# Moving a transpose between two halves of the last window products, and small steps in the build-up of a fused convolution and expert kernel

## The chip, the cores and the metric

One Trainium2 chip, all 8 of its cores; each core works on one image of the batch of eight, and nothing is exchanged between them. The metric is the device time of the slowest core in microseconds (us). Names of engines in the rows: PE is TensorE (matmul and transpose), PEld its weight load, DVE VectorE, ACT ScalarE, POOL GpSimd, SP SyncE. L12 is line 12 of the kernel before.

## What is computed

For each image, 64 channels on 16 by 16 positions:

```
x = x + deform_conv(layernorm_over_channels(x))      # 3x3, 8 groups of channels, 9 taps
t = tokens(x)                                        # 256 tokens of 64
t = t + experts(layernorm(t))                        # 16 experts, hidden 128, top 2 of 16

deform_conv: off, attn = conv3x3(x)                  # 144 and 72 channels
  attn = softmax over the 9 taps (per group)
  samp = bilinear sample of x at base + off          # per group, tap, position
  out  = sum over groups, taps of samp * attn * w_out, + b_out
experts: p = softmax(y @ gate_w + gate_b), top 2, renormalised
  h = silu(y @ w1[e]) * (y @ w2[e]);  out = sum_e p_e * (h @ w3[e])
```

## The kernel before

The 256 tokens of an image are two tiles of 128 (j = 0 and 1). The bilinear sample is made by matrix products: for each unit (one tap of one tile, 18 units, u = 0 to 17) a weight array of 8 channel groups by 4 rows by 16 columns per token is built as row factors times column factors (`build_weights`, L292), transposed on TensorE, copied out of PSUM by ScalarE (the evacuation), and multiplied with windows of the image (`window_products`, L1028). Five windows of rows are multiplied for each token, and VectorE then picks the right one (`pick`, L577).

Two units make one group, n = 0 to 8. Groups 0 and 1 are built by VectorE, groups 2 to 8 by GpSimd. Group 0 is built in two halves, one unit each, group 1 in one instruction. Groups 0 and 1 are transposed unit by unit (`transposes`, L996, evacuated by `evacuate`, L821), the later ones as whole groups in halves of the tokens (`split_transposes`, L1009, evacuated by `evacuate_group`, L814). The column factors are made by a subtraction (`col_distances`, GpSimd, L366), an absolute value (`abs_columns`, ScalarE, L848) and a hat function (`hat_columns`, ScalarE, L856), part by part; the row factors by `rows` on VectorE, `row_weights` on ScalarE (L803, L805) and `row_weights` on VectorE (L530). The softmax steps on VectorE are `soft(j, step)`: "amax" (L543), "ash" (the difference from the maximum, L546), "asum", "arec", "ashare"; its exponential is on ScalarE (L796).

Each engine works through a list that is written out by hand, strictly in order, and waits at each instruction for semaphores. TensorE's order is: products of group n-1, transposes of group n+1 and so on. After the products of group 5 it transposes the picked samples of tile 0 (`tail_transposes`, `tail_last`), after those of group 6 it makes the output of tile 0's convolution (`tail_conv`, L1061). VectorE then has five steps for tile 0 (`residual_norm(0, step)`): "x1" adds the input (L602), "stats" (L606), "moments" (L609), "eps" (L612), then GpSimd takes the power -0.5 (L388), and "y" normalises (L616). TensorE transposes y (`y_transpose(0)`, L1067), ScalarE copies it out (`y_first(0)`, L837), and the gate (L1073) and the expert products (`hidden(q)`, L1091, `expert_out(q)`, L1106) follow. `hidden(0)` also waits for the pick of group 7, whose PSUM bank it overwrites.

What hands over from VectorE to the others in the picks is three semaphores and a fourth: `s_pairs` (first select, L585), `s_upper` (second select, L589), `s_lower` (copy, L591), `s_pick` (last select, L594); the last select waits for both of the ones before it. The products of group n wait for `s_pick` of group n-2.

Of the kernel before, what the change touches and what calls it, by code (L numbers as in the profile page):

```python
# [26 lines left out]
G, CG, KK = 8, 8, 9  # L27
# [70 lines left out]
def block_kernel(nc, x_tokens, w_pos, w_xl, positions, small, w_out, gate, gate_bias, w1, w2, w3, out):  # L98
    with ExitStack() as ctx:
# [359 lines left out]
        def _(dve):  # L459
# [114 lines left out]

            past = beyond[:].rearrange("p j s v -> p (j s) v").bitcast(U32)

            def pick(n):  # L577

                bank = MM_BANK + 2 * (n % 2)
                slots = banks[:, bank:bank + 2, :].rearrange("p u (g x) -> p (u g) x", x=SLOT)  # L580
                of = slots[:, :, 0:CW].rearrange("p s (c v) -> p s c v", v=WINS)
                picked = samp[:, 2 * n:2 * n + 2].rearrange("p u g c -> p (u g) c")
# [8 lines left out]
                nc.vector.tensor_copy(picked, of[:, :, :, 0]).then_inc(s_lower, 1)  # L591
                dve.wait_ge(s_upper, n + 1)
                dve.wait_ge(s_lower, n + 1)
                nc.vector.copy_predicated(picked, past[:, ours, 1].unsqueeze(2).broadcast_to([P, 2 * G, CG]),  # L594
                                          of[:, :, :, 2]).then_inc(s_pick, 1)

            def residual_norm(j, step):

# [61 lines left out]
            rows("b", "beyond")  # L660
            first_columns()
            soft(0, "amax")
            rows("b", "count")
            soft(0, "ash")
            rows("b", "trow")
            row_weights(0)
            build(0, (0,))
# [7 lines left out]
            row_weights(2)  # L675
            soft(1, "ash")
            rows("c", "count")
            build(1, group_units(1))
            rows("c", "trow")
            soft(1, "asum")  # L680
            rows("c", "drow")
# [1 line left out]
            soft(1, "ashare")  # L683
            pick(0)
            row_weights(3)
            for n in range(1, 7):
                pick(n)
            for step in ("x1", "stats", "moments", "eps", "y"):
                residual_norm(0, step)
            pick(7)  # L690
            pick(8)
# [85 lines left out]
        def _(act):  # L777
# [106 lines left out]
            exponentials(1)  # L884
            abs_columns(0, 2)
            hat_columns(0, 2)
            abs_columns(1, 0)
            evacuate(2)
            evacuate(3)
            row_weights("c")  # L890
            hat_columns(1, 0)
            for n in range(1, GROUPS):
# [34 lines left out]
        def _(pe):  # L927
# [57 lines left out]

            def transposes(u):
                n = u // 2
                pe.wait_ge(s_wgt[n], 2 if u == 1 else 1)
# [24 lines left out]
            def window_products(n):  # L1013
# [8 lines left out]
                for u in group_units(n):  # L1022
                    pe.wait_ge(s_ev, u + 1 if n < SPLIT_GROUP else 2 * n + 2)
                    bank = MM_BANK + 2 * (n % 2) + u % 2
                    for a in range(PAIRS):
                        slots = banks[:, bank, 2 * SLOT * a:2 * SLOT * (a + 1)].rearrange("p (e x) -> p e x", e=2)
                        for half in HALVES:
                            last = nc.tensor.matmul(slots[half, :, 0:CW], wgt_t[:, u % EVAC_BUFS, a, half], win[:, a],  # L1028
                                                    start=True, stop=True)
                    last.then_inc(s_mm, 1)  # L1030

            def tail_transposes(j):

# [80 lines left out]
            for n in range(GROUPS):  # L1114
# [11 lines left out]
                    tail_last(0)  # L1126
                if n == 6:
                    tail_conv(0)
                if n == 8:
                    y_transpose(0)  # L1130
            gate_logits(0)
            for q in range(len(EXPERT_STEPS)):
                hidden(q)
# [68 lines left out]
```

## Time and profile before

| what | value |
|---|---|
| median of 3 runs | 55.85 us (55.6 to 57.56) |
| the profiled execution | 55.94 us |
| its span, first to last instruction, slowest core (core 6) | 54.0 us |
| spans of the eight cores | 53.5 to 54.0 us |
| granted TensorE clock, mean of each core | 0.986 to 1.000 |
| TensorE busy from 19 to 25 us, and from 25 to 30 us | 5.90 and 4.88 us |
| GpSimd busy from 14 to 19 us, and from 19 to 25 us | 5.00 and 6.00 us |
| ScalarE busy from 14 to 19 us | 4.76 us |
| mean of one evacuation (L814) | 591 ns |

The execution's own time lies 1.94 us above its span. A row of the timeline gives the start in us, the length in us, the engine, the line, the operation and its tiles, and how many instructions were merged (x16); the text in brackets is the idle time of the engine before it and who ended that. The length of merged instructions runs from the first start to the last end.

### The profile page before, as it was taken

What the parts mean: (1) busy time and instruction counts of PE and PEld (TensorE: products, weight loads), DVE (VectorE), ACT (ScalarE), POOL (GpSimd) and SP (SyncE); (2) the same over time, 40 slices, a digit from 0 to 9 for tenths busy, and PEclk for the clock granted to TensorE, in tenths of its full rate; (3) what the DMA queues carried; (4) which work ended last, traced back from release to release, by engine and by line L of the source; (5) the groups of instructions that cost most, each with busy time, mean ns of one, the idle gap of its engine ahead of it and who ended that gap; (6) DMA issues with size and microseconds to landing.
All of it is one profiled execution on the core that took longest, in us unless ns stands there. A gap on an engine that the chain in (4) does not pass through costs nothing.

```text
span 54.0 us, 2155 instructions; the slowest of 8 cores (53.5 to 54.0 us)
## 1 busy us (share of the span) xinstructions
PE 47.2 (87%) x861; PEld 40.5 (75%) x861; DVE 38.4 (71%) x141; ACT 30.4 (56%) x65; POOL 28.0 (52%) x44
## 2 busy tenths in 40 slices
PE   2999999998885989998999999799999999999500
PEld 1767699985664888897889987797988988878300
DVE  3872659799996383585480858869978789979750
ACT  0660956799999939994848070979042343142200
POOL 5830001974899999999993030030040690487300
PEclk9999999999999999999999999999999999999999
DMA  0594169999700000000000000000000000001001
GB/s 0 145 105 168 58 121 243 200 223 250 251 19 6 12 0 0 0 12 0 0 0 18 0 0 0 0 12 6 0 0 0 0 12 0 0 0 36 0 0 24
DMA packets 1554, 2.60 MB, mean 48 GB/s; under 512 B 772, under 2 KB 1160, under 8 KB 1416
## 3 DMA queue, kind: packets, MB, share of 16 engines
q1 hardware_dynamic: 1392, 2.43, 19.5%
q8 instruction: 7, 0.11, 0.9%
q10 hardware_dynamic: 152, 0.02, 0.3%
q14 instruction: 3, 0.02, 0.2%
HBM read 2.39 MB, written 0.07 MB: 45 GB/s over the span
## 4 chain that ended last, share of the span: by engine, by line
PE 50%; ACT 14%; POOL 12%; issue 9%; DVE 9%; POOLq 0%; DVEq 0%
PE banks L1091 15%; POOL wgt L292 10%; PE banks L1028 9%; PE banks L931 7%; PE banks L1106 6%; PE banks L1009 4%; ACT silu L915 3%; PE banks L958 3%; POOL hcol L366 3%; PE banks L1061 3%; ACT hcol L848 2%; ACT wgt_t L814 2%; ACT hcol L856 2%; DVE partial L732 2%; DVE hid L701 1%
## 5 line engine op out<-in xcount | busy, mean ns | idle before, releaser
L292 POOL TENSOR_TENSOR wgt<-wrow,hcol 128x1024 f32<-128x1024 f32 x7 | 13.4, 1934 | 1.0 <-ACT hcol L856 1.0
L1028 PE MATMUL banks<-win,wgt_t 128*64 128x80 f32 x288 | 12.2, 236 | 0.4 <-ACT wgt_t L821 0.3
L1028 PEld LDWEIGHTS banks<-win,wgt_t 128*64 128x64 f32 x288 | 10.6, 137 | 1.4 <-issue 0.5
L915 ACT ACTIVATE silu<-banks 128x512 f32<-128x512 f32 (+1 forms) x9 | 4.9, 550 | 8.9 <-PE banks L1091 8.1
L1091 PE MATMUL banks<-y_ch,w12s 64*128 64x128 f32 x128 | 9.4, 284 | 0.0
L814 ACT ACTIVATE wgt_t<-banks 128x512 f32<-128x512 f32 x14 | 7.6, 591 | 3.2 <-PE banks L1009 3.2
L1091 PEld LDWEIGHTS banks<-y_ch,w12s 64*128 64x128 f32 x128 | 7.9, 187 | 0.4
L366 POOL TENSOR_TENSOR hcol<-px,cst 128x384 f32<-128x384 f32 (+1 forms) x5 | 4.4, 885 | 6.4 <-DVE px L569 6.1
L585 DVE COPY_PREDICATED banks<-beyond,banks 128x256 f32<-128x256 uint32 x9 | 3.8, 426 | 4.9 <-PE banks L1028 4.9
L701 DVE TENSOR_TENSOR hid<-silu,banks 128x512 f32<-128x512 f32 (+1 forms) x9 | 5.6, 626 | 1.6 <-ACT silu L915 1.4
L931 PE MATMUL banks<-warm 128*128 128x256 bf16 x27 | 5.7, 377 | 1.1 <-DVE warm L460 1.1
L1106 PE MATMUL banks<-w3s,hid 128*64 128x64 f32 x128 | 5.7, 229 | 0.6 <-DVE hid L701 0.6
L1009 PE MATMUL banks<-ident,wgt 64*128 64x64 f32 x112 | 5.0, 228 | 1.2 <-ACT wgt_t L821 0.8
L1106 PEld LDWEIGHTS banks<-w3s,hid 128*64 128x64 f32 x128 | 4.5, 137 | 2.0 <-DVE hid L701 1.4
L1009 PEld LDWEIGHTS banks<-ident,wgt 64*128 64x128 f32 x112 | 4.1, 138 | 2.2 <-issue 1.6
L931 PEld LDWEIGHTS banks<-warm 128*128 128x128 bf16 x27 | 3.4, 132 | 2.3 <-DVE warm L460 1.1
L426 POOL TENSOR_TENSOR total<-total,scaled 128x256 f32<-128x256 f32 x4 | 2.9, 726 | 4.1 <-DVE disp L655 2.0
L388 POOL TENSOR_TENSOR rstd<-var_eps,minus_half 128x1 f32<-128x1 f32 x2 | 1.1, 550 | 6.3 <-DVE var_eps L612 6.3
L594 DVE COPY_PREDICATED samp<-beyond,banks 128x128 f32<-128x128 uint32 x9 | 2.7, 305 | 0.9
L848 ACT ACTIVATE hcol<-hcol 128x384 f32<-128x384 f32 (+2 forms) x6 | 3.1, 522 | 0.2 <-DVE hcol L567 0.2
L856 ACT ACTIVATE hcol<-hcol 128x384 f32<-128x384 f32 (+2 forms) x6 | 3.1, 518 | 0.1
L394 POOL TENSOR_TENSOR gexp<-euler,gdif 128x1 f32<-128x1 f32 x2 | 1.1, 550 | 3.6 <-DVE gdif L635 3.5
(115 smaller groups left out, 76.8 us busy)
## 6 DMA issues: line engine op xcount, KB each, us to landing
w12s<-in_w SPq DMA_DIRECT2D x2, 512.0 KB, 5.9
w3s<-in_w SPq DMA_DIRECT2D x1, 512.0 KB, 8.5
wxl<-in_w_xl SPq DMA_DIRECT2D x1, 360.0 KB, 4.6
wp<-in_w_pos SPq DMA_DIRECT2D x1, 180.0 KB, 3.7
wo<-in_w_out SPq DMA_DIRECT2D x1, 160.0 KB, 6.4
x_tok<-in_x SPq DMA_DIRECT2D x1, 64.0 KB, 1.8
out_tokens<-result SPq DMA_DIRECT2D x2, 32.0 KB, 1.5
cst<-in_small ACTq DMA_DIRECT2D x1, 20.0 KB, 2.0
```

Source lines behind the costliest of these rows:

```text
L292: return eng.tensor_tensor(wgt[n % WGT_BUFS][:, lo:hi], row_factors(units[0], units[-1] + 1).unsqueeze(3).broadcast_to(shape), hcol[:, s, ...
L366: nc.gpsimd.tensor_tensor(hcol[:, SAMPLES * j + lo:SAMPLES * j + hi, :], px[:, j, lo:hi].unsqueeze(2).broadcast_to(shape), col_no.unsqueez ...
L701: nc.vector.tensor_tensor(hid[q % 2][:, 0:width], silu[q % 2][:, 0:width], banks[:, H2_BANK + q % 2, 0:width], ALU.mult).then_inc(s_hid, 1)
L814: nc.scalar.activation(wgt_t[:, first:first + 2, :, tokens], banks[:, TR_BANK + h, :] .rearrange("p (u a t) -> p u a t", u=2, a=PAIRS), AC ...
L848: nc.scalar.activation(cols, cols, ACT.Abs).then_inc(s_abscol, 1)
L856: nc.scalar.activation(cols, cols, ACT.Relu, bias=1.0, scale=-1.0).then_inc(s_hcol, 1)
L915: nc.scalar.activation(silu[q % 2][:, 0:width], banks[:, H1_BANK + q % 2, 0:width], ACT.Silu).then_inc(s_silu, 1)
L931: nc.tensor.matmul(banks[:, MM_BANK, 0:2 * P], warm[:, 0:P], warm[:, 0:2 * P], start=True, stop=True)
L1009: last = nc.tensor.transpose(banks[:, TR_BANK + h, col:col + C], wgt[n % WGT_BUFS][tokens, g:g + 2] .rearrange("p g r w -> p (g r w)"), id ...
L1028: last = nc.tensor.matmul(slots[half, :, 0:CW], wgt_t[:, u % EVAC_BUFS, a, half], win[:, a], start=True, stop=True)
L1091: last = nc.tensor.matmul(banks[:, bank + q % 2, P * i:P * (i + 1)], w12[rows, first + i, :], y_ch[rows, j], start=True, stop=True)
L1106: last = nc.tensor.matmul(banks[half, EO_BANK + q % 2, C * i:C * (i + 1)], hid[q % 2][:, tokens], w3s[:, first + i, :], start=True, stop=True)
```

## The change

Four things are moved; no arithmetic is added or removed.

1. TensorE: `y_transpose(0)` stood behind the last products of the loop (group 8); it now stands between their two units (after unit 16, ahead of unit 17).
2. VectorE: `pick` is cut into three functions. For group 6, "x1" of tile 0 goes between the two selects and the copy, and "stats" between the copy and the last select. The copy now names a wait for `s_pairs`. Before, all of pick 6 stood ahead of "x1".
3. Group 1 is built in two instructions, one unit each, and its transposes wait for their own unit; on ScalarE `abs_columns(1, 0)` goes from ahead of the evacuations of units 2 and 3 to behind them.
4. `soft(0, "ash")` goes ahead of `rows("b", "count")` on VectorE.

```
--- before.py
+++ after.py
@@ -574,12 +574,15 @@
 
             past = beyond[:].rearrange("p j s v -> p (j s) v").bitcast(U32)
 
-            def pick(n):
+            def product_blocks(n):
 
                 bank = MM_BANK + 2 * (n % 2)
                 slots = banks[:, bank:bank + 2, :].rearrange("p u (g x) -> p (u g) x", x=SLOT)
-                of = slots[:, :, 0:CW].rearrange("p s (c v) -> p s c v", v=WINS)
-                picked = samp[:, 2 * n:2 * n + 2].rearrange("p u g c -> p (u g) c")
+                return slots[:, :, 0:CW].rearrange("p s (c v) -> p s c v", v=WINS)
+
+            def pick_pairs(n):
+
+                of = product_blocks(n)
                 ours = slice(2 * G * n, 2 * G * (n + 1))
                 dve.wait_ge(s_mm, 2 * n + 2)
                 nc.vector.copy_predicated(of[:, :, :, 0:4:2],
@@ -588,11 +591,27 @@
                 dve.wait_ge(s_pairs, n + 1)
                 nc.vector.copy_predicated(of[:, :, :, 2], past[:, ours, 3].unsqueeze(2).broadcast_to([P, 2 * G, CG]),
                                           of[:, :, :, 4]).then_inc(s_upper, 1)
-                nc.vector.tensor_copy(picked, of[:, :, :, 0]).then_inc(s_lower, 1)
+
+            def pick_lower(n):
+
+                picked = samp[:, 2 * n:2 * n + 2].rearrange("p u g c -> p (u g) c")
+                dve.wait_ge(s_pairs, n + 1)
+                nc.vector.tensor_copy(picked, product_blocks(n)[:, :, :, 0]).then_inc(s_lower, 1)
+
+            def pick_upper(n):
+
+                picked = samp[:, 2 * n:2 * n + 2].rearrange("p u g c -> p (u g) c")
+                ours = slice(2 * G * n, 2 * G * (n + 1))
                 dve.wait_ge(s_upper, n + 1)
                 dve.wait_ge(s_lower, n + 1)
                 nc.vector.copy_predicated(picked, past[:, ours, 1].unsqueeze(2).broadcast_to([P, 2 * G, CG]),
-                                          of[:, :, :, 2]).then_inc(s_pick, 1)
+                                          product_blocks(n)[:, :, :, 2]).then_inc(s_pick, 1)
+
+            def pick(n):
+
+                pick_pairs(n)
+                pick_lower(n)
+                pick_upper(n)
 
             def residual_norm(j, step):
 
@@ -660,8 +679,8 @@
             rows("b", "beyond")
             first_columns()
             soft(0, "amax")
+            soft(0, "ash")
             rows("b", "count")
-            soft(0, "ash")
             rows("b", "trow")
             row_weights(0)
             build(0, (0,))
@@ -675,7 +694,8 @@
             row_weights(2)
             soft(1, "ash")
             rows("c", "count")
-            build(1, group_units(1))
+            build(1, (2,))
+            build(1, (3,))
             rows("c", "trow")
             soft(1, "asum")
             rows("c", "drow")
@@ -683,9 +703,14 @@
             soft(1, "ashare")
             pick(0)
             row_weights(3)
-            for n in range(1, 7):
+            for n in range(1, 6):
                 pick(n)
-            for step in ("x1", "stats", "moments", "eps", "y"):
+            pick_pairs(6)
+            residual_norm(0, "x1")
+            pick_lower(6)
+            residual_norm(0, "stats")
+            pick_upper(6)
+            for step in ("moments", "eps", "y"):
                 residual_norm(0, step)
             pick(7)
             pick(8)
@@ -884,9 +909,9 @@
             exponentials(1)
             abs_columns(0, 2)
             hat_columns(0, 2)
-            abs_columns(1, 0)
             evacuate(2)
             evacuate(3)
+            abs_columns(1, 0)
             row_weights("c")
             hat_columns(1, 0)
             for n in range(1, GROUPS):
@@ -985,7 +1010,7 @@
 
             def transposes(u):
                 n = u // 2
-                pe.wait_ge(s_wgt[n], 2 if u == 1 else 1)
+                pe.wait_ge(s_wgt[n], u % 2 + 1)
                 if u == 0:
                     pe.wait_ge(s_img_low, 3)
                     pe.wait_ge(s_img_up, 2)
@@ -1028,6 +1053,8 @@
                             last = nc.tensor.matmul(slots[half, :, 0:CW], wgt_t[:, u % EVAC_BUFS, a, half], win[:, a],
                                                     start=True, stop=True)
                     last.then_inc(s_mm, 1)
+                    if u == UNITS - 2:
+                        y_transpose(0)
 
             def tail_transposes(j):
 
@@ -1126,8 +1153,6 @@
                     tail_last(0)
                 if n == 6:
                     tail_conv(0)
-                if n == 8:
-                    y_transpose(0)
             gate_logits(0)
             for q in range(len(EXPERT_STEPS)):
                 hidden(q)
```

## Rows read from the trace of the kernel before

**Rows 1.** The page: TensorE's busy time, share of the span, instructions.

```profile
PE 47.2 (87%) x861; PEld 40.5 (75%) x861; DVE 38.4 (71%) x141; ACT 30.4 (56%) x65; POOL 28.0 (52%) x44
```

**Rows 2.** Timeline of TensorE, the end of the loop and the y transpose of tile 1.

```profile
30.83 2.67 PE L1028 MATMUL banks<-win,wgt_t 128*64 128x80 f32 x64
33.43 0.33 PE L1067 MATMUL banks<-ident,y_tok 128*128 128x128 f32 x1
34.13 0.39 PE L1073 MATMUL banks<-gw,y_ch 64*128 64x16 f32 x2 [0.37 <-ACT y_ch L837]
34.40 2.06 PE L1091 MATMUL banks<-y_ch,w12s 64*128 64x128 f32 x32
...
41.42 0.33 PE L1067 MATMUL banks<-ident,y_tok 128*128 128x128 f32 x1
41.68 0.69 PE L1106 MATMUL banks<-w3s,hid 128*64 128x64 f32 x16
```

**Rows 3.** Timeline of ScalarE behind the y transpose of tile 0.

```profile
33.80 0.28 ACT L837 ACTIVATE y_ch<-banks 128x128 f32<-128x128 f32 x1 [1.77 <-PE banks L1067]
...
35.60 0.60 ACT L915 ACTIVATE silu<-banks 128x512 f32<-128x512 f32 x1
```

**Rows 4.** Timeline of VectorE, pick 6, the steps of tile 0, end of pick 7.

```profile
30.19 0.29 DVE L589 COPY_PREDICATED banks<-beyond,banks 128x128 f32<-128x128 uint32 x1
30.40 0.28 DVE L591 COPY samp<-banks 128x128 f32<-128x128 f32 x1
30.78 0.31 DVE L594 COPY_PREDICATED samp<-beyond,banks 128x128 f32<-128x128 uint32 x1
30.99 0.22 DVE L602 TENSOR_TENSOR x<-banks,x_tok 128x64 f32<-128x64 f32 x1
...
31.72 0.15 DVE L612 TENSOR_SCALAR var_eps<-moments 128x1 f32<-128x1 f32 x1
32.54 0.35 DVE L616 TENSOR_SCALAR y_tok<-x,moments,rstd 128x128 f32<-128x128 f32 x1 [0.67 <-POOL rstd L388]
...
33.85 0.30 DVE L594 COPY_PREDICATED samp<-beyond,banks 128x128 f32<-128x128 uint32 x1
```

**Rows 5.** Timeline of VectorE and ScalarE around the first exponential.

```profile
9.01 0.22 DVE L543 TENSOR_REDUCE amax<-banks 128x8 f32<-128x72 f32 x1
...
9.44 0.22 DVE L546 TENSOR_TENSOR ash<-banks,amax 128x72 f32<-128x72 f32 x1
...
9.70 0.23 ACT L796 ACTIVATE banks<-ash 128x72 f32<-128x72 f32 x1 [0.30 <-DVE ash L546]
```

**Rows 6.** Timeline of all engines, groups 0 and 1, in order of start.

```profile
13.16 1.69 PE L1028 MATMUL banks<-win,wgt_t 128*64 128x80 f32 x32 [0.26 <-ACT wgt_t L821]
...
13.66 1.22 DVE L292 TENSOR_TENSOR wgt<-banks,hcol 128x1024 f32<-128x1024 f32 x1
...
14.94 1.09 PE L996 MATMUL banks<-ident,wgt 128*128 128x128 f32 x8
15.04 0.51 ACT L848 ACTIVATE hcol<-hcol 128x384 f32<-128x384 f32 x1
...
15.63 1.08 ACT L821 ACTIVATE wgt_t<-banks 128x512 f32<-128x512 f32 x2
...
17.84 1.06 ACT L814 ACTIVATE wgt_t<-banks 128x512 f32<-128x512 f32 x2
```

**Rows 7.** Timeline of all engines from group 4 to 6, in order of start.

```profile
18.27 3.82 POOL L292 TENSOR_TENSOR wgt<-wrow,hcol 128x1024 f32<-128x1024 f32 x2
...
22.04 0.85 POOL L366 TENSOR_TENSOR hcol<-px,cst 128x384 f32<-128x384 f32 x1
...
23.64 1.33 PE L1028 MATMUL banks<-win,wgt_t 128*64 128x80 f32 x32
23.91 1.07 ACT L814 ACTIVATE wgt_t<-banks 128x512 f32<-128x512 f32 x2
...
25.12 0.71 PE L1009 MATMUL banks<-ident,wgt 64*128 64x64 f32 x16
```

More of the change, by code:

```diff
@@ L575, in _, with product_blocks, pick_pairs @@
             past = beyond[:].rearrange("p j s v -> p (j s) v").bitcast(U32)
-            def pick(n):
+            def product_blocks(n):
                 bank = MM_BANK + 2 * (n % 2)
                 slots = banks[:, bank:bank + 2, :].rearrange("p u (g x) -> p (u g) x", x=SLOT)
-                of = slots[:, :, 0:CW].rearrange("p s (c v) -> p s c v", v=WINS)
-                picked = samp[:, 2 * n:2 * n + 2].rearrange("p u g c -> p (u g) c")
+                return slots[:, :, 0:CW].rearrange("p s (c v) -> p s c v", v=WINS)
+            def pick_pairs(n):
+                of = product_blocks(n)
                 ours = slice(2 * G * n, 2 * G * (n + 1))
@@ L590, in pick, with pick_lower, pick_upper @@
                                           of[:, :, :, 4]).then_inc(s_upper, 1)
-                nc.vector.tensor_copy(picked, of[:, :, :, 0]).then_inc(s_lower, 1)
+            def pick_lower(n):
+                picked = samp[:, 2 * n:2 * n + 2].rearrange("p u g c -> p (u g) c")
+                dve.wait_ge(s_pairs, n + 1)
+                nc.vector.tensor_copy(picked, product_blocks(n)[:, :, :, 0]).then_inc(s_lower, 1)
+            def pick_upper(n):
+                picked = samp[:, 2 * n:2 * n + 2].rearrange("p u g c -> p (u g) c")
+                ours = slice(2 * G * n, 2 * G * (n + 1))
                 dve.wait_ge(s_upper, n + 1)
@@ L594, in pick @@
                 nc.vector.copy_predicated(picked, past[:, ours, 1].unsqueeze(2).broadcast_to([P, 2 * G, CG]),
-                                          of[:, :, :, 2]).then_inc(s_pick, 1)
+                                          product_blocks(n)[:, :, :, 2]).then_inc(s_pick, 1)
+            def pick(n):
+                pick_pairs(n)
+                pick_lower(n)
+                pick_upper(n)
             def residual_norm(j, step):
@@ L662, in _ @@
             soft(0, "amax")
+            soft(0, "ash")
             rows("b", "count")
-            soft(0, "ash")
             rows("b", "trow")
@@ L677, in _ @@
             rows("c", "count")
-            build(1, group_units(1))
+            build(1, (2,))
+            build(1, (3,))
             rows("c", "trow")
@@ L685, in _ @@
             row_weights(3)
-            for n in range(1, 7):
+            for n in range(1, 6):
                 pick(n)
-            for step in ("x1", "stats", "moments", "eps", "y"):
+            pick_pairs(6)
+            residual_norm(0, "x1")
+            pick_lower(6)
+            residual_norm(0, "stats")
+            pick_upper(6)
+            for step in ("moments", "eps", "y"):
                 residual_norm(0, step)
@@ L886, in _ @@
             hat_columns(0, 2)
-            abs_columns(1, 0)
             evacuate(2)
             evacuate(3)
+            abs_columns(1, 0)
             row_weights("c")
@@ L987, in transposes @@
                 n = u // 2
-                pe.wait_ge(s_wgt[n], 2 if u == 1 else 1)
+                pe.wait_ge(s_wgt[n], u % 2 + 1)
                 if u == 0:
@@ L1030, in window_products @@
                     last.then_inc(s_mm, 1)
+                    if u == UNITS - 2:
+                        y_transpose(0)
             def tail_transposes(j):
@@ L1128, in _ @@
                     tail_conv(0)
-                if n == 8:
-                    y_transpose(0)
             gate_logits(0)
```

## The prediction

> **What bounds the kernel now.** I read the page first: TensorE is busy for 47.2 of 54.0 us [rows 1], so what it waits for, and what it does late, sets the time. Then the timeline engine by engine at the four places that the change touches, looking each time for who waits last. The sum is made against the profiled execution, 55.94 us (a span of 54.0 and 1.94 around it); it lies 0.09 above the median of 55.85, so what comes out is lowered by up to that for the median.
>
> The reader is to see three things. First, at the end of the loop TensorE has one real hole: the y transpose starts at 33.43, its copy on ScalarE runs from 33.80 to 34.08, and only at 34.13 does the gate begin; 0.37 us of it is idle [rows 2, 3]. Nothing else is queued on TensorE that could fill it. Second, the build-up is a chain through ScalarE: the evacuations of units 2 and 3 run from 15.63 to 16.71, that of group 2 from 17.84 to 18.90, and TensorE's next transposes wait for it [rows 6]. Third, from the middle on GpSimd sets a floor: it ends the last column subtraction at 22.89, ScalarE needs it for two column steps, and the evacuation behind these starts at 23.91 and ends at 24.98, while TensorE's products of group 4 end at 24.97; the next transposes start at 25.12 [rows 7]. What the early part gains or loses has to come through this place.
>
> **1. The y transpose between the halves.** The 64 matmul instructions of groups 7 and 8 start from 30.83 on, and the y transpose starts at 33.43: 2.60 for four units, 0.65 each [rows 2]. The first unit of group 8 is thus issued by 33.43 - 0.65 = 32.78, and there the transpose now stands. Its place in the stream costs 0.26 (tile 1's: 41.42 to 41.68, when the next matmul starts [rows 2]). So unit 17 goes from 33.04 to 33.69 and the gate can start at 33.69 instead of 34.13: a gain of 0.44 less some 0.02 of handing over, 0.42 taken. The transpose itself isn't saved, the hole behind it is filled. Conditions, each with its cover:
> - y must be there at 32.78. It ended at 32.89 before [rows 4], so by the order of before TensorE would stand for 0.11 or, with the hand-over, 0.16. Part 2 removes that.
> - The copy: 0.37 behind the transpose's start, 0.28 long [rows 2, 3]: 33.15 to 33.43, so 0.26 ahead of the gate. Hidden under unit 17.
> - The table of the silu is loaded on ScalarE between that copy and the first silu (34.08 to 35.60 before [rows 3]). The copy moves by 0.65, the silu by 0.42, so the load has 0.23 more room, not less.
> - The first expert product waits for pick 7, which ended at 34.15 and had 0.25 of cover to 34.40 [rows 2, 4]. If the product moves by 0.42 the pick has to move too; part 2 again.
> - Pick 8 waits for unit 17, now about 0.25 later (the transpose ahead of it). VectorE reached it only at 34.05 before, behind pick 7, 0.20 after that one's last select at 33.85 [rows 4]. It now starts at about 33.80, 0.25 earlier than before; the difference of the gate's two largest values then comes 0.25 earlier, ahead of the first silu's product on VectorE. Cost nothing.
>
> **2. The steps of tile 0 among those of pick 6.** On VectorE a step that needs the one ahead starts about 0.03 to 0.10 behind its end; one that doesn't starts before that end: the last select of pick 6 is 0.31 long from 30.78, and "x1" starts at 30.99, 0.21 on; the copy starts at 30.40, 0.21 behind a select of 0.29 [rows 4]. So independent steps between dependent ones come nearly free. Worked through: second select 30.19; "x1" 30.40 (the convolution's output, on TensorE ahead of the transposes of group 8, is there by 30.3); copy 30.54 to 30.82; "stats" 30.74 to 30.97; last select 30.93 to 31.24; "moments" 31.14; "eps" 31.36 instead of 31.72: 0.36 sooner. The power on GpSimd and y follow at the same distance, so y ends at 32.53 and pick 7 at 33.79. That is 0.25 of cover for the transpose at 32.78, and pick 7 is done 0.19 ahead of the first expert product, which now wants to start at 33.98. Price: pick 6 ends at 31.24, 0.15 later than at 31.09. Who waits for it: the products of group 8, from about 32.14 on; cover 0.9. The added wait of the copy for the first select is fulfilled whenever the second select has been issued; bounds 0 and about 0.05 each (the nearest rows, x1's fulfilled wait, show 0 beyond the 0.21 pitch [rows 4]); taken 0, since VectorE idles at the head of the picks.
>
> Here the row can be weighed against the Trainium skill. The page "VectorE: DVE Perf Modes", section "The DRAIN you can't avoid", says that the next operation does not start until the pipeline has emptied, and lets only one that isn't held start earlier. The trace shows the earlier start in every pair above. By the strict half of that rule the interleaving would hide nothing; what a VectorE without overlap would do here is worked out among the rivals, from rows.
>
> **3. The exponential sooner.** The maximum ends at 9.23, the difference starts at 9.44 behind a reduction, and the exponential at 9.70 [rows 5]. Without the reduction ahead of it the difference starts at 9.26, ends at 9.48, and the exponential starts at 9.53: 0.17 sooner. From there to the evacuation of unit 1 ScalarE is without a pause, so its part of the chain moves by up to 0.17; the build of group 1 and TensorE's products of group 0 move with it, and these end at about 14.68 instead of 14.85 [rows 6]. Bounds 0 and 0.17; taken 0.17.
>
> **4. Group 1 in two units, the absolute value later.** The build ran from 13.66 to 14.88, and the transposes started at 14.94 behind it [rows 6]. With the first unit ready at half of that, they start as TensorE comes free, at 14.68: 0.26 sooner. The second unit's build ends no later than 14.94 even at an extra 0.07, in time. Both evacuations move by 0.26, to end at 16.45. But the absolute value (0.51, of which about 0.10 overlaps its neighbour: two evacuations of 0.591 take 1.08) no longer lies ahead of them, in the time when ScalarE would have waited for the transposes; it lies behind them, ahead of the row factors, the hat and the evacuation of group 2 [rows 6]. So these come at -0.26 + 0.41 = +0.15: the evacuation of group 2 ends at 19.05 instead of 18.90, and TensorE is 0.15 **late**, not early. The row and column factors that GpSimd needs for group 4 come 0.15 later as well; it started at 18.27 [rows 7] with about 0.2 of slack to them, so it stays within 0.05.
>
> At the floor this is taken back: TensorE's products of group 4 end at 24.97 + 0.15 = 25.12, which is when the evacuation behind GpSimd's columns let the next transposes start anyway [rows 7]. So parts 3 and 4 together come out at between 0.00 and +0.05; taken +0.02. From 25.12 on TensorE goes through without a large pause to the place of part 1.
>
> **Sum.** -0.42 + 0.02 = -0.40: 55.54 against the profiled 55.94, 55.45 against the median; I say 55.5. That is 0.7%, and 2% (1.1 us) is about what a measurement of this kernel tells from no change.
>
> **The rivals.**
> - **ScalarE's late chain comes through.** If the evacuations of units 2 and 3 don't come sooner (the products of group 0 don't end sooner, or the transposes hold them), the absolute value is added in full: +0.41 to +0.51 at 17.84, of which 0.15 is taken up at 25.12. GpSimd, with its 0.2 of slack, is then some 0.27 late. Net of the end's gain: -0.42 + 0.3 = -0.1, 55.8. For it: ScalarE is busy 4.76 of the 5 us there. Against: TensorE was held by the build, by 0.09, and by the exponential's chain. Chance 0.17.
> - **The early gain comes through.** If GpSimd starts group 4 by up to 0.17 sooner, the floor sinks too: -0.42 - 0.15, 55.4. For it: GpSimd's first build waits for ScalarE's chain, which is sooner. Against: group 4 needs the row factors, which are later. Chance 0.11.
> - **No overlap on VectorE.** Laid end to end from 30.48, the six steps "x1", copy, "stats", last select, "moments", "eps" end at 31.85, as before (31.87), and y at 32.89. The transpose starts at 32.94, the gate could at 33.85, and the first expert product waits for pick 7 until 34.20 instead of 34.40: -0.20, 55.74. The page of the skill named above would have it so. Against: the rows of part 2. Chance 0.05.
> - **Slower: TensorE stands in the middle of group 8.** The transpose is now ahead of unit 17, so whatever delays y holds back unit 17, pick 8 and the experts alike; before it held back only the experts. With the transpose at time t the gate starts at t + 0.91, so this is slower than before from t = 33.22, that is from a y that ends 0.65 after 32.53. "x1" would have to wait for the convolution that long at 30.40, with the rest of pick 6 queued behind it. At 1 us late, 56.3. Against: y ended at 32.89 even in the old order. Chance 0.04.
>
> **How the numbers follow.** The forecast itself (a gain of 0.3 to 0.5 us) has 0.63. All cases but the last lie between 55.2 and 55.9 with the spread of executions, seen in 55.6, 55.85 and 55.94 of the same kernel, about 0.2 either way. The range is 55.1 to 56.0: its low end the early gain coming through at the low end of that spread, its high end the late chain in full at the high end. Faster by over 2% would need 1.1 us, twice the largest gain that any case gives: 0.03. Slower by over 2%: the slower rival at its worst, or something that no row shows: 0.03. Within 2%: 0.94.
>
> **What would show it.** In the profile after: the wait of the gate for y's copy (0.37) gone and the gate's start 0.4 sooner; y's transpose near 32.8 with less than 0.05 of idle TensorE ahead of it; "eps" starting 1.2 us behind the second select of pick 6 instead of 1.5; the exponential at 9.53; group 1's transposes at 14.7, the absolute value behind the evacuations, and the evacuation of group 2 later than 17.84, by 0.15; the transposes at 25.12 where they were. The prediction is wrong if the middle differs from +0.02 by over 0.15, or if the gain of 0.42 shrinks on its way, for instance because VectorE's route through the gate values becomes what the expert sums wait for.

## Result and profile after

The change makes the kernel faster by 0.33%: ratio 0.9967 (95% interval 0.9954 to 0.9981), medians 55.70 and 55.88 us over 20 runs each, some 0.18 us. The time lies in the range given, the direction was right, but the forecast gain of 0.40 us is more than twice the measured one. The profiled execution took 55.62 us, with spans of 53.1 to 53.7 by core.

Timeline of TensorE in the changed kernel, the end of the loop, against [rows 2]:

```profile
30.83 2.12 PE L1053 MATMUL banks<-win,wgt_t 128*64 128x80 f32 x48
32.88 0.33 PE L1094 MATMUL banks<-ident,y_tok 128*128 128x128 f32 x1
33.15 0.77 PE L1053 MATMUL banks<-win,wgt_t 128*64 128x80 f32 x16
33.85 0.39 PE L1100 MATMUL banks<-gw,y_ch 64*128 64x16 f32 x2
34.02 2.10 PE L1118 MATMUL banks<-y_ch,w12s 64*128 64x128 f32 x32
36.05 0.66 PE L1069 MATMUL banks<-ident,samp 128*128 128x128 f32 x4
```

In the kernel before, the instruction behind the first expert products was this:

```profile
36.39 0.33 PE L1042 MATMUL banks<-ident,samp 128*128 128x128 f32 x1
```

The loop's last products start at 30.83 in both traces, so the clocks can be laid on each other. The hole ahead of the gate is gone: the gate starts at 33.85 instead of 34.13, the first expert products at 34.02 instead of 34.40. What follows those starts at 36.05 instead of 36.39.

In stretches of 0.03 us the same timelines show single matmuls. The start of group 8's products in the kernel before:

```profile
32.17 0.29 PE L1028 MATMUL banks<-win,wgt_t 128*64 128x80 f32 x2
```

The same in the changed kernel, and its last product ahead of the transpose:

```profile
32.18 0.29 PE L1053 MATMUL banks<-win,wgt_t 128*64 128x80 f32 x2
...
32.72 0.23 PE L1053 MATMUL banks<-win,wgt_t 128*64 128x80 f32 x1
```

From there to the gate the changed kernel takes 1.67 (32.18 to 33.85) for two units and the transpose; the kernel before took 1.26 (32.17 to 33.43) for the two units alone. The transpose thus costs 0.41 in the stream. Of that 0.27 lies between its own start and the next product's (32.88, 33.15), and most of the rest ahead of it: 0.16 from the last product's start to its own (32.72, 32.88), where the products of a unit stand some 0.04 apart (16 in 0.65).

Timeline of VectorE there, against [rows 4], and of ScalarE, against [rows 3]:

```profile
30.19 0.29 DVE L592 COPY_PREDICATED banks<-beyond,banks 128x128 f32<-128x128 uint32 x1
30.40 0.22 DVE L621 TENSOR_TENSOR x<-banks,x_tok 128x64 f32<-128x64 f32 x1
30.53 0.28 DVE L599 COPY samp<-banks 128x128 f32<-128x128 f32 x1
30.73 0.22 DVE L625 BATCH_NORM_STATS2 stats<-x 128x6 f32<-128x64 f32 x1
30.92 0.31 DVE L607 COPY_PREDICATED samp<-beyond,banks 128x128 f32<-128x128 uint32 x1
31.12 0.17 DVE L628 BATCH_NORM_AGGREGATE moments<-stats 128x2 f32<-128x6 f32 x1
31.33 0.15 DVE L631 TENSOR_SCALAR var_eps<-moments 128x1 f32<-128x1 f32 x1
32.15 0.35 DVE L635 TENSOR_SCALAR y_tok<-x,moments,rstd 128x128 f32<-128x128 f32 x1 [0.67 <-POOL rstd L388]
...
33.46 0.30 DVE L607 COPY_PREDICATED samp<-beyond,banks 128x128 f32<-128x128 uint32 x1
```

```profile
33.25 0.28 ACT L862 ACTIVATE y_ch<-banks 128x128 f32<-128x128 f32 x1 [1.22 <-PE banks L1094]
...
35.28 0.60 ACT L940 ACTIVATE silu<-banks 128x512 f32<-128x512 f32 x1 [0.24 <-PE banks L1118]
```

The six steps overlap as forecast: "eps" starts at 31.33 instead of 31.72, y ends at 32.50, pick 7 at 33.76 instead of 34.15. Each step starts within 0.03 of its forecast.

The build-up, all engines in order of start, against [rows 5 to 7]:

```profile
9.50 0.23 ACT L821 ACTIVATE banks<-ash 128x72 f32<-128x72 f32 x1
...
12.95 1.69 PE L1053 MATMUL banks<-win,wgt_t 128*64 128x80 f32 x32
13.43 1.29 DVE L292 TENSOR_TENSOR wgt<-banks,hcol 128x512 f32<-128x512 f32 x2
14.57 1.09 PE L1021 MATMUL banks<-ident,wgt 128*128 128x128 f32 x8
15.26 1.08 ACT L846 ACTIVATE wgt_t<-banks 128x512 f32<-128x512 f32 x2 [0.33 <-PE banks L1021]
16.23 0.53 ACT L873 ACTIVATE hcol<-hcol 128x384 f32<-128x384 f32 x1
17.89 1.06 ACT L839 ACTIVATE wgt_t<-banks 128x512 f32<-128x512 f32 x2
18.28 3.81 POOL L292 TENSOR_TENSOR wgt<-wrow,hcol 128x1024 f32<-128x1024 f32 x2 [0.17 <-DVE wrow L530]
22.05 0.84 POOL L366 TENSOR_TENSOR hcol<-px,cst 128x384 f32<-128x384 f32 x1
23.69 1.33 PE L1053 MATMUL banks<-win,wgt_t 128*64 128x80 f32 x32
23.91 1.07 ACT L839 ACTIVATE wgt_t<-banks 128x512 f32<-128x512 f32 x2
25.12 0.71 PE L1034 MATMUL banks<-ident,wgt 64*128 64x64 f32 x16
```

GpSimd's build of group 4 waits for the row factors of VectorE. They are, in the kernel before:

```profile
17.56 0.45 DVE L530 SCALAR_TENSOR_TENSOR wrow<-hrow,banks 128x288 f32<-128x288 f32 x1 [0.37 <-ACT hrow L805]
```

and in the changed kernel:

```profile
17.60 0.46 DVE L530 SCALAR_TENSOR_TENSOR wrow<-hrow,banks 128x288 f32<-128x288 f32 x1 [0.59 <-ACT hrow L830]
```

ScalarE now stands idle for 0.33 ahead of the evacuations and has the absolute value (16.23) behind them; GpSimd waits 0.17 for the row factors ahead of group 4, and starts 0.22 behind their end (18.06, 18.28); and at 25.12 all is where it was.

**Which yardstick.** Cores start their work at different moments (GpSimd's first build lies between 13.19 and 13.70 us in the cores of the trace before, between 12.93 and 13.49 after), so spans of single executions compare badly. Two stretches don't vary with the core by more than 0.02. **Stretch A** runs from the start of GpSimd's first build to that of group 7's transposes: 14.01 before, 14.22 after. **Stretch B** runs from there to the start of the last sum on VectorE: 24.23 before, 23.89 after. The "mean core" is the mean span over eight cores and all runs but the slow ones (in some executions of any of these kernels a few cores take a few per cent longer, mostly at a lower granted clock); "outside" is an execution's own time less its longest span (median). Four numbers thus say where a time comes from.

### The profile page after: what moved, and what is told of

Read it like the earlier page. It is cut to its first block, busy times and chain, and to the rows that moved or that the text cites. A ratio compares the mean times of both kernels' runs of the same rounds, so it can differ in the third digit from the quotient of the medians.

```text
span 53.7 us, 2156 instructions; the slowest of 8 cores (53.1 to 53.7 us)
## 1 busy us (share of the span) xinstructions
PE 47.2 (88%) x861; PEld 40.5 (75%) x861; DVE 38.4 (72%) x142; ACT 30.4 (57%) x65; POOL 28.1 (52%) x44
## 4 chain that ended last, share of the span: by engine, by line
PE 64%; ACT 17%; DVE 9%; issue 5%; DVEq 0%
PE banks L1053 18%; PE banks L1118 15%; PE banks L1034 8%; PE banks L956 7%; PE banks L1133 6%; ACT wgt_t L846 4%; ACT silu L940 3%; ACT hcol L881 3%; PE banks L983 3%; PE banks L1088 3%; ACT hcol L873 2%; ACT wgt_t L839 2%; DVE partial L757 2%; DVE hid L726 1%; ACT hrow L828 1%
```

## The experiments

Ratios are to the kernel before on the same chip. Mean cores and "outside" of the kernel before, measured beside each set of experiments: 53.68 (first four rows), 53.59 (next four), 53.59 (ash_and_end to before_plus_one), 53.58 (before_plus_two, _three) and 53.56 us (the rest); 1.83 to 1.85 us.

| kernel | ratio (95%) | A | B | mean core | outside |
|---|---|---|---|---|---|
| before_again | 0.9977 (0.9942 to 1.0012) | 14.01 | 24.23 | 53.66 | 1.84 |
| after_again | 0.9962 (0.9934 to 0.9990) | 14.22 | 23.89 | 53.39 | 1.95 |
| end_only | 0.9946 (0.9920 to 0.9972) | 14.01 | 23.89 | 53.37 | 1.83 |
| front_only | 1.0004 (0.9968 to 1.0041) | 14.22 | 24.23 | 53.75 | 1.93 |
| abs_back | 0.9943 (0.9922 to 0.9963) | 14.01 | 23.89 | 53.08 | 1.95 |
| no_units | 0.9968 (0.9952 to 0.9983) | 14.39 | 23.89 | 53.42 | 1.84 |
| no_ash | 0.9994 (0.9976 to 1.0012) | 14.22 | 23.88 | 53.43 | 1.95 |
| y_only | 0.9999 (0.9980 to 1.0018) | 14.01 | 24.23 | 53.57 | 1.82 |
| ash_and_end | 0.9916 (0.9897 to 0.9935) | 14.01 | 23.88 | 53.08 | 1.83 |
| y_h1_first | 1.0050 (1.0032 to 1.0069) | 14.02 | 24.50 | 53.86 | 1.86 |
| steps_only | 0.9986 (0.9969 to 1.0002) | 14.01 | 24.17 | 53.54 | 1.89 |
| before_plus_one | 1.0013 (0.9996 to 1.0030) | 14.01 | 24.24 | 53.61 | 1.96 |
| before_plus_two | 0.9995 (0.9974 to 1.0016) | 14.01 | 24.23 | 53.56 | 1.81 |
| before_plus_three | 1.0056 (1.0034 to 1.0077) | 14.02 | 24.23 | 53.89 | 1.77 |
| before_plus_four | 1.0062 (1.0029 to 1.0096) | 14.01 | 24.23 | 53.85 | 1.83 |
| before_plus_one_act | 1.0009 (0.9980 to 1.0038) | 14.01 | 24.24 | 53.58 | 1.82 |
| after_win_pool | 0.9953 (0.9924 to 0.9983) | 14.22 | 23.89 | 53.30 | 1.85 |
| ash_end_win_pool | 0.9980 (0.9953 to 1.0007) | 14.01 | 23.88 | 53.09 | 2.17 |

**The two kernels again.** before_again:

> The kernel before, unchanged, timed against itself, for its spans by core in many executions. Theory A (one profiled execution was taken for the typical one): the profile before, with a slowest core of 54.0 us and a median core of 53.75, lay above the usual; here the median core is near 53.6 and the slowest near 53.9, and only some 0.2 us of the 0.35 between the two profiles is the change's. Theory B (the change gives 0.35 in every core, and something outside the span or in the spread over the cores takes half of it back): the median core is at 53.75 here as well, 0.33 above the 53.42 of the changed kernel, while the execution's own time is only 0.18 longer than the changed kernel's. Ratio to the kernel before 1.000 within 0.002 by both.

after_again:

> The changed kernel, unchanged, on the same chip as the others. Ratio 0.9967 within 0.002 as measured; by theory A the median core is 0.2 us below that of before_again, by theory B 0.35. In the profile, from the start of group 7's transposes to the end 23.88 us in every core.

Theory A fell: the mean core of the kernel before is 53.68 over 31 runs, that of the changed kernel 53.39, a difference of 0.29 and not 0.2. Theory B held in its first half: something outside the span takes part of it back. The changed kernel's time outside is 1.95, that of the kernel before 1.84. B's number for the median core (0.35) was too high: the median core fell by 0.28.

**Halves of the change.** end_only is the changed kernel with the build-up as before, front_only with the end as before:

```
end_only:   -build(1, (2,)); build(1, (3,))        +build(1, group_units(1))
            -evacuate(2); evacuate(3); abs_columns(1, 0)   +abs_columns(1, 0); evacuate(2); evacuate(3)
            -soft(0, "ash"); rows("b", "count")    +rows("b", "count"); soft(0, "ash")
front_only: -if u == UNITS - 2: y_transpose(0)     +if n == 8: y_transpose(0)
            -pick_pairs(6); "x1"; pick_lower(6); "stats"; pick_upper(6)   +pick(6); "x1"; "stats"
```

> Parts 1 and 2 alone: the y transpose between the units of group 8 and the steps of tile 0 among those of pick 6; build-up and exponential as before. If the build-up parts net to nothing, as predicted, the same time as the changed kernel (ratio 0.9967 within 0.0015), the next transposes at 25.12 in the slowest core's terms (14.0 us from GpSimd's first build to group 7's transposes), and the last part shortened by 0.35. Rival: parts 3 and 4 cost about 0.15 us net, which is where the missing half went; then this one is at 0.993.

> Parts 3 and 4 alone: exponential sooner, group 1 in two units, the absolute value behind the evacuations; the end as before. If they net to nothing: ratio 1.000 within 0.0015, GpSimd's first build 0.2 sooner and 0.2 more from there to group 7's transposes. Rival (they cost what is missing): 1.003.

The end alone takes the 0.34 off stretch B. The build-up adds 0.21 to A in front_only, as in the changed kernel; against it stands the sooner exponential, about 0.17, ahead of A. Net cost 0.04 by the stretches and 0.06 by the mean core (53.75 against 53.68). And front_only has the longer time outside, end_only hasn't.

**Parts of the build-up.** Each starts from the changed kernel. Where group 1 is one build again, the wait of its transposes is the old one too, here as in end_only.

```
abs_back:  -evacuate(2); evacuate(3); abs_columns(1, 0)
           +abs_columns(1, 0); evacuate(2); evacuate(3)
no_units:  -build(1, (2,)); build(1, (3,))      +build(1, group_units(1))
no_ash:    -soft(0, "ash"); rows("b", "count")  +rows("b", "count"); soft(0, "ash")
```

> The changed kernel with one line of ScalarE put back: the absolute value of tile 1's first columns ahead of the evacuations of units 2 and 3, as in the kernel before. Theory M (the change's own order costs 0.21 us from GpSimd's first build to group 7's transposes, 14.22 instead of 14.01, because the absolute value fills no wait of ScalarE any more): that stretch is 14.01 again, the build comes as soon as in the changed kernel, so the mean core is 0.2 below the changed kernel's 53.40. Rival: with the transposes of unit 2 sooner, the absolute value now holds up the evacuation, and the stretch stays at 14.2. Time outside the span: 1.95 if the added instruction of VectorE or the sooner exponential brings it, 1.84 if the place of the absolute value does. Ratio to the kernel before 0.993 in the first case, 0.991 in the second.

> The changed kernel with group 1 built in one instruction again. Theory M: the transposes of unit 2 start 0.17 later (behind the whole build), all of ScalarE's list with them, and the stretch from GpSimd's first build to group 7's transposes grows from 14.22 to about 14.39; mean core 0.17 above the changed kernel's. Rival: GpSimd's own chain covers it, and nothing changes. Time outside the span: 1.84 if it is the added instruction that lengthened it to 1.95, 1.95 otherwise.

> The changed kernel with the softmax difference behind the count again, so the exponential later. Theory M: the exponential and GpSimd's first build come 0.17 later after the first columns, the stretch behind stays 14.22, and the mean core is 0.17 above the changed kernel's 53.40; the ratio to the kernel before then about 0.999. Rival: the gain was lost in the wait for GpSimd, and the time stays at the changed kernel's. Time outside the span: 1.95 unless the sooner exponential lengthened it.

Theory M held in A: 14.01, 14.39 and 14.22. Its mean cores came less exactly. Each against its own kernel before, they are 0.51 (abs_back), 0.17 (no_units) and 0.16 us lower (no_ash), the changed kernel's 0.29: so 0.22 better, as expected, but 0.12 and 0.13 worse where 0.17 was. Timeline of ScalarE in abs_back: the absolute value fills the wait, and the evacuations start right behind it.

```profile
14.71 0.51 ACT L873 ACTIVATE hcol<-hcol 128x384 f32<-128x384 f32 x1
15.14 1.08 ACT L846 ACTIVATE wgt_t<-banks 128x512 f32<-128x512 f32 x2
```

In no_units, GpSimd's rows show what carries ScalarE's delay on: it waits 0.34 instead of 0.17 for the row factors that come from ScalarE.

```profile
18.48 1.93 POOL L292 TENSOR_TENSOR wgt<-wrow,hcol 128x1024 f32<-128x1024 f32 x1 [0.34 <-DVE wrow L530]
```

The time outside separates the kernels by something else. In the first eight rows of the table it is 1.93 to 1.95 with group 1 in two instructions, 1.82 to 1.84 without. The ratio of no_units is the changed kernel's: the two units save 0.12 inside by the mean core (0.17 by stretch A) and cost 0.11 outside.

**Group 1 in one build, with the sooner exponential and the end.** ash_and_end takes part 3 of the change back. The expectation counts as the prediction's working does, where that part is number 4 and the exponential number 3:

> Parts 1, 2 and 3 without part 4: the exponential sooner and the end of the changed kernel; group 1 in one build, the absolute value where it was. Theory M: the whole build-up is shifted by 0.17 and keeps its stretch of 14.01, so the mean core is as low as with the two units (0.51 below the kernel before). Theory O (the added instruction of VectorE costs 0.10 us outside the span): the time outside is 1.84, and the ratio comes to 0.991, better than abs_back (0.9943) by 0.1 us. Rival: without the two units the stretch grows as in no_units, the mean core is only 0.35 below the kernel before, ratio 0.994.

Both theories held. This is the fastest kernel of all, 0.84% below the kernel before, though from 6 runs and with an interval that overlaps that of abs_back. A is 14.01 without the two units as well: once the absolute value is back in its place, GpSimd's chain sets the stretch, and the two units gain nothing behind it.

**Parts of the end.** y_only has part 1 alone, steps_only part 2 alone; y_h1_first changes the order of the first expert products in y_only:

```
 hidden(0): for i in range(4): w1[i], w2[i]            # as before, waits for pick 7 first
+           for i in range(4): w1[i]; wait for pick 7; for i in range(4): w2[i]
```

> Part 1 alone: only the y transpose between the units of group 8; the steps of tile 0 stay behind pick 6, the build-up as before. By the prediction's working: TensorE waits about 0.1 for y ahead of the transpose, the first expert product then waits for pick 7 (done at 34.15 in the terms of the slowest core before), and the last part is 0.2 shorter than before instead of the 0.345 seen with part 2 too. Rival: y and pick 7 hold nothing up, and the last part is 0.3 shorter or more without part 2.

> Part 2 alone: tile 0's steps among those of pick 6, y's transpose behind the products as before. Theory P: pick 7 ends 0.39 sooner, but the gate now waits for the copy of y as before (starts 3.30 after the products of group 7), so the first expert products come 0.05 to 0.10 sooner only; last part 24.15. Rival: pick 7 alone is what matters, last part near 23.9.

> Part 1 alone (as y_only), and in the first expert step the products with w1 ahead of those with w2; only those with w2 wait for pick 7, whose bank they overwrite. Theory P (pick 7 sets the start of the first expert products, 0.25 after its end, in the kernel before, in y_only and in the changed kernel): the products with w1 start some 0.2 behind the gate, and the last part falls from y_only's 24.23 to about 24.0. Rival: the gate or the copy of y sets that start, and the last part stays at 24.23.

y_only gains nothing, where 0.2 was expected. Its trace, TensorE:

```profile
30.74 2.12 PE L1047 MATMUL banks<-win,wgt_t 128*64 128x80 f32 x48
32.84 0.33 PE L1088 MATMUL banks<-ident,y_tok 128*128 128x128 f32 x1
...
33.80 0.39 PE L1094 MATMUL banks<-gw,y_ch 64*128 64x16 f32 x2
34.31 2.06 PE L1112 MATMUL banks<-y_ch,w12s 64*128 64x128 f32 x32
```

and VectorE's pick 7:

```profile
33.75 0.30 DVE L607 COPY_PREDICATED samp<-beyond,banks 128x128 f32<-128x128 uint32 x1
```

The gate is 0.24 sooner, counted from the start of the loop's last products (3.06 instead of 3.30), but the first expert products start at 3.57, exactly as before: 0.26 behind the end of pick 7 (34.05). In the kernel before they started 0.25 behind it (34.15, 34.40), in the changed one 0.26 (33.76, 34.02). In the kernel before pick 7 held them, and the gate stood only 0.06 behind it as the next bound: with part 2 alone pick 7 ends 0.39 sooner, the gate stays, and the products come 0.22 behind the gate (34.09, 34.31):

```profile
34.09 0.39 PE L1097 MATMUL banks<-gw,y_ch 64*128 64x16 f32 x2 [0.37 <-ACT y_ch L861]
34.31 2.05 PE L1115 MATMUL banks<-y_ch,w12s 64*128 64x128 f32 x32
36.29 0.66 PE L1066 MATMUL banks<-ident,samp 128*128 128x128 f32 x4
```

From the gate to what follows these products (36.29 here) it is then 2.20, and in the changed kernel too (33.85, 36.05), where pick 7 ends later: with both parts the gate is the bound, and pick 7 costs nothing more. Part 1 alone is worth 0.00, part 2 alone 0.06, both together 0.34. y_h1_first bears the wait out and misses the time: with the wait moved behind the products with w1, they start 0.24 behind the gate,

```profile
33.96 0.39 PE L1094 MATMUL banks<-gw,y_ch 64*128 64x16 f32 x2
34.20 2.58 PE L1116 MATMUL banks<-y_ch,w12s 64*128 64x128 f32 x32
```

but the 32 then take 2.58 instead of 2.06, and stretch B grows to 24.50, where about 24.0 was expected.

**The time outside the span.** Five kernels change only how many instructions VectorE or ScalarE has, with work of one column where the engine waits anyway; two move a memset to GpSimd:

```
before_plus_one:  for n in 1..6: pick(n)   +if n == 3: nc.vector.memset(spare, 0.0)
before_plus_two, _three, _four: behind picks 2 and 3; 2 to 4; 2 to 5
before_plus_one_act:                       +if n == 6: nc.scalar.activation(spare, cst[:, 0:1], Copy)
after_win_pool, ash_end_win_pool:  -nc.vector.memset(win, 0.0)   +nc.gpsimd.memset(win, 0.0)
```

> The kernel before with one instruction more on VectorE: a memset of one column of an unused tile behind pick 3, where VectorE waits for TensorE. The stretches inside stay at 14.01 and 24.23. Theory O: the time outside the span goes from 1.84 to 1.95 and the ratio to 1.002. Rival: it isn't the number of VectorE's instructions but something of the two-unit build itself, and it stays at 1.84.

> The changed kernel with one memset (the windows' tile) moved from VectorE to GpSimd, so that VectorE has 141 instructions again and the program still 2156. Theory O1 (the number of VectorE's instructions sets the 0.10 us outside the span): the time outside is 1.84. Theory O2 (the program's total does): 1.95. Inside, cores whose input comes early may start up to 0.3 sooner, since VectorE's memsets end sooner; the stretches stay at 14.22 and 23.88.

> The kernel before with four more memsets of one column on VectorE, behind picks 2, 3, 4 and 5. If the time outside the span grows by steps (theory O, one more block of instructions): 1.95, as with one. If each instruction costs: 1.84 + 4 x 0.10 = 2.24. Stretches inside unchanged, since VectorE waits there.

> The kernel before with one more copy of one column on ScalarE in group 6, where it waits for TensorE. Theory O1 (VectorE's own count): the time outside stays at 1.84. Theory O2 (the total count): 1.95. Stretches inside unchanged.

> The best kernel so far (ash_and_end) with the same memset moved from VectorE to GpSimd: VectorE has 140 instructions. If the time outside goes by a step that lies between 141 and 142, it stays at 1.84; if each VectorE instruction counts, 1.74. The slowest core's input comes late, so its start gains little; ratio to the kernel before 0.991, at best 0.988 if the early cores' gain counts.

> The kernel before with two more memsets of one column on VectorE (143 instructions), behind picks 2 and 3, where VectorE waits. So far the time outside the span is 1.84 at 141 and 145, 1.95 at 142 and 2.19 at 140 instructions of VectorE, and 1.83 with one more on ScalarE. Theory Q (the place of VectorE's last instructions in blocks of four): here some value of its own, and 144 like 140. Rival R (a random property of each build): no relation.

> The kernel before with three more such memsets on VectorE (144 instructions), behind picks 2, 3 and 4. Theory Q: the time outside the span is near 2.19, as at 140, and the ratio 1.006. Rival R: anything; near 1.84 would speak against Q.

One more memset on VectorE alone reproduces the changed kernel's 0.10 (1.96), and one taken off the changed kernel brings it back to 1.85; one more on ScalarE doesn't (1.82). So it is VectorE's instructions and not the program's total (O1). The counts, as the page gives them for before_plus_one and ash_end_win_pool:

```profile
PE 47.3 (87%) x861; PEld 40.2 (74%) x861; DVE 38.3 (71%) x142; ACT 30.5 (56%) x65; POOL 28.1 (52%) x44
```

```profile
PE 47.1 (88%) x861; PEld 40.0 (75%) x861; DVE 38.0 (71%) x140; ACT 30.4 (57%) x65; POOL 28.3 (53%) x45
```

But neither a step nor a slope fits: 2.17 at 140, 1.84 at 141, 1.95 at 142, 1.81 at 143, 1.77 at 144, 1.83 at 145. At 144 and 145 a loss shows inside the span: what is left of it behind the end of VectorE's last sum is 2.04 to 2.34 us by core, instead of 1.87 to 1.92 in nearly every core of the others, while A and B are unchanged. Taken together, the time from the end of the last sum to the end of the execution is some 4.05 us at 140, 3.7 at 141, 3.8 at 142, 3.7 at 143 and 3.9 to 4.0 at 144 and 145. The period of four (theory Q) fell at 144: 1.77 outside instead of 2.19, though its ratio of 1.006 came, from inside the span.

The traces show one thing that goes with the count in order. Among the DMA transfers are loads of instructions, and with 143, 144 and 145 one more of queue q14 (8 KB) falls inside the span. The page of before_plus_one has

```profile
q14 instruction: 3, 0.02, 0.2%
```

and that of before_plus_three

```profile
q14 instruction: 4, 0.03, 0.2%
```

The last load of this queue starts, in most cores, 3.5 us behind the end of the last sum with 140 instructions, 3.0 with 141 and 142, 1.2 with 143 and 0.4 with 144 and 145. In the last two cases it runs beside the transfer of the output, which then takes 1.7 us from issue to landing instead of 1.4 to 1.5. The output's last transfer (its KB, and the us from issue to landing) in before_plus_two, from 51.9 us on:

```profile
out_tokens<-result SPq DMA_DIRECT2D x1, 32.0 KB, 1.5
```

and in before_plus_three:

```profile
out_tokens<-result SPq DMA_DIRECT2D x1, 32.0 KB, 1.7
```

That is the 0.25 inside the span. That the load slows the transfer is argued from the two falling together, not shown by a run of its own. And it doesn't explain the changed kernel's 0.10: at 141 and 142 the load starts within 0.07 of the same moment. What sets the time outside was not found.

## Why the prediction was right or wrong

The forecast was -0.42 at the end, +0.02 in the build-up, 0 elsewhere. The runs show -0.34, +0.04 and +0.10: -0.20 us, against the 0.18 measured. Two terms of the sum failed: the time around the span, put at nothing, and the cost of the transpose in the stream.

- **The term that was missing (0.10).** The prediction took what lies around the span, 1.94 in one execution, as fixed, and counted the added build instruction only as an extra 0.07 of VectorE's time. It isn't fixed: by the medians over many runs it went from 1.84 to 1.95 with the added instruction. The two profiled executions hide this, with 1.94 before and 1.92 after.
- **The end's size (0.08).** The step that failed is "Its place in the stream costs 0.26". That is the distance from the transpose's start to the next matmul's (41.42 to 41.68); the 0.16 ahead of the transpose was left out. The cost was 0.41, so the gate came at 33.85, not 33.69. Some of it came back, as the experts follow 0.17 behind the gate, not 0.27, with the first at 34.02 (33.98 forecast); their first steps then took 0.04 more (34.02 to 36.05 instead of 34.40 to 36.39).
- **Pick 7's "0.25 of cover" was no cover.** The 0.25 between its end and the first expert product is the hand-over. The prediction had part 1 as the gain and part 2 as its condition; y_only (0.00) shows that pick 7 and the hole bound together. The sum survived since part 2 moved pick 7 by 0.39: by the prediction's own end of pick 7 (33.79) and this hand-over the first product comes at about 34.05, 0.07 behind the 33.98 of the sum. The rival without overlap on VectorE, priced at -0.20, would have been near 0 (an estimate from the same hand-over).
- **Part 2 right.** "eps" 0.39 sooner (0.36 forecast). On the early start behind an unfinished step, where the prediction set rows against the Trainium skill ("VectorE: DVE Perf Modes", "The DRAIN you can't avoid"), the changed trace agrees with the rows: 0.13 to 0.21 between starts for steps of 0.22 to 0.31. That also agrees with the other half of the section, by which an operation that isn't held starts earlier. Pick 8 came 0.08 sooner (33.97 instead of 34.05), not 0.25, as it had to wait for unit 17; nothing waited for it.
- **Parts 3 and 4 (numbered as in the prediction) near, in part by luck.** Exponential 0.17 sooner (no_ash), group 1's transposes 0.33 sooner (0.26 forecast), the evacuation of group 2 0.09 later (0.15 forecast), the transposes of group 6 0.04 later (0.02 forecast). These are like for like: the core of the trace after had begun 0.04 sooner (VectorE's first columns at 8.49 instead of 8.53), so the 25.12 of both traces hides 0.04. Two sizes were off against each other. The row factors came 0.09 later, not 0.15, and the "about 0.2 of slack" that GpSimd had to them was 0.04: the changed kernel shows a hand-over of 0.22, and before GpSimd started 0.26 behind them (18.01, 18.27). With 0.15 and a slack of 0.04, GpSimd would have been some 0.11 late (an estimate from these rows) and not 0.05. That the changed order of the absolute value spoils what the exponential gains was priced; abs_back shows it: 0.21.
- **"The early gain comes through"** (a rival at 0.11) is what abs_back and ash_and_end do, once ScalarE's order is put right.

## What to carry to other kernels

When two chains end close to one another at a wait, the distance from a releaser's end to the waiter's start is not slack until some row of the same pair shows it shorter; look at it in a second place before calling it cover. What an instruction costs between two others is read on both sides of it: the gap ahead of it counts as well as the time to the next. Work put where an engine would have waited is free there and costs its full length anywhere else, so moving it past what it filled the wait for undoes a gain made ahead of it. For changes below half a per cent compare stretches within a core and the time outside the span separately: starts that differ between cores by 0.5 us hide both.

## What the runs showed of the hardware

- With 140 to 145 instructions on VectorE the time behind the last sum was 3.7 to 4.05 us, without order in it; why is open. One instruction more (141 to 142) cost 0.10 us of it (1.84 to 1.96) although it ran where VectorE was idle; one more on ScalarE cost nothing (1.82). The last 8 KB load of instructions on queue q14 came sooner the higher the count (3.5 us behind the last sum at 140, 0.4 at 144 and 145), and the output's transfer took 1.7 us instead of 1.4 to 1.5 where they fell together.
- Matmuls of a 64-row contraction that take turns between the upper and lower half of the rows took 2.06 us for 32 (y_only); with the first 16 all in one half and the last 16 all in the other, 2.58 us (y_h1_first). The wait between the two is no part of it: pick 7 ended at 34.20, as the first of them started, and a hand-over of 0.26 was over long before the sixteenth. The new order also writes one PSUM bank 16 times in a row where the two banks took turns; no run separates the halves from the banks.
- A 128-wide transpose between two units of window products cost 0.41 in the stream, not the 0.27 from its start to the next product's: 0.16 pass between the start of the last product ahead and its own (32.72, 32.88), where the products within a unit stand 0.04 apart.
- Where TensorE waits for VectorE's pick 7, the first expert products start 0.25 to 0.26 behind its end, in three kernels (before, y_only, changed). GpSimd starts 0.22 behind the row factors where it waits for them.
